# Softmax denominators: GpSimd adds the key tiles first, TensorE multiplies the sum with ones once per step

### What is the reference?

```python
q, k, v = split(layernorm(x) @ w_qkv)        # (4, 512, 512) each, 16 heads of 32
q, k = rope(rmsnorm(q, q_gamma)), rope(rmsnorm(k, k_gamma))
scores = einsum('bhqd,bhkd->bhqk', q, k) / sqrt(32)   # causal mask, NEG = -1e30
attn = softmax(scores, axis=-1)              # exp(s - max) / sum over keys
x = x + (attn @ v) @ w_out
x = x + quant_dequant(layernorm(x)) @ quant_dequant(w_ffn).T   # blocks of 128, e4m3
```

### What was edited?

For steps 3 to 12 the exponentials of key tiles 1, 2 and 3 are added onto those of key tile 0, in place in rows 0 to 3 of `prob`, by six additions on GpSimd (two heads each: 2x384, 2x256 and 2x128 elements per partition). They start once all ten exponentials of the step and its first `pv` chunk are done, and they stand in GpSimd's order at the head of the next step. TensorE waits for all six (`sum_keys`) after the last `pv` chunk, and multiplies the four summed rows with ones. The ones products of the three chunks are left out for these steps. ScalarE's exponentials of the step after wait for the end of the new products instead of chunk by chunk. GpSimd's power of the first layer norm moves behind the additions, and the power of the second one stays ahead of them.

```diff
--- before.py
+++ after.py
@@ -63,6 +63,8 @@
 Q8_AT = (0, 2)
 FFN_AT = (1, 3)
 
+POOL_STEPS = range(3, 13)
+SUM_PARTS = 6
 SCORES_AT = (0, 1, 2, 4, 5, 6, 7, 9, 10, 11, 12)
 MAX_AT = 14
 
@@ -217,6 +219,7 @@
         s_m = sem("shift_loaded")
         s_T = sem("t_scores_done")
         s_exp = sem("exp_done")
+        s_ksum = sem("key_tiles_added")
         s_pv = sem("pv_done")
         s_dt = sem("den_transposed")
         s_dr = sem("den_reciprocal")
@@ -559,8 +562,16 @@
                             mm = pe.matmul(dst[c, kt * P:N], lhs, prob[:, u, lo:lo + N - kt * P],
                                            start=(kt == 0), stop=(last_chunk and n == len(by_kt) - 1),
                                            skip_group_check=True)
-                if True in sums:
+                if True in sums or (s in POOL_STEPS and need != 8):
                     mm.then_inc(s_pv, 1)
+
+            def sum_keys(s):
+
+                pe.wait_ge(s_ksum, SUM_PARTS * (s - POOL_STEPS[0] + 1))
+                for j in range(HG):
+                    mm = pe.matmul(dn[j * HD:(j + 1) * HD, :], ones[:], prob[:, j, :], start=True, stop=True,
+                                   skip_group_check=True)
+                mm.then_inc(s_pv, 1)
 
             def out_proj(p, t, s):
                 if t == 0:
@@ -917,8 +928,11 @@
                             scores(s, hg, SCORES_AT.index(c))
                         if c == MAX_AT:
                             transpose_max(s, hg)
-                    attend(s - 1, (hg - 1) % G, range(4, 8), 8, False, False)
-                    attend(s - 1, (hg - 1) % G, range(8, 10), 10, False, True)
+                    sums = (False,) if s - 1 in POOL_STEPS else (False, True)
+                    attend(s - 1, (hg - 1) % G, range(4, 8), 8, False, False, sums)
+                    attend(s - 1, (hg - 1) % G, range(8, 10), 10, False, True, sums)
+                    if s - 1 in POOL_STEPS:
+                        sum_keys(s - 1)
                     for k in range(5):
                         slot_work(b, hg, k, first, last)
                         t_scores(s, hg, 2 * k, more1)
@@ -928,7 +942,8 @@
                                 pe.wait_ge(s_mneg, s + 1)
                                 keep_warm(sp_[0], 2)
                             attend(s, hg, range(0, 4), 4, True, False, (False,))
-                    attend(s, hg, range(0, 4), 4, False, False, (True,))
+                    if s not in POOL_STEPS:
+                        attend(s, hg, range(0, 4), 4, False, False, (True,))
 
             pe.wait_ge(s_ident, 1)
             for t in range(TT):
@@ -990,7 +1005,7 @@
                 if s == 0 and v == 0:
                     act.wait_ge(s_wlo, G * len(W_PARTS))
                 if s > 0 and v in (0, 4, 8):
-                    act.wait_ge(s_pv, 3 * (s - 1) + v // 4 + 1)
+                    act.wait_ge(s_pv, 3 * s if s - 1 in POOL_STEPS else 3 * (s - 1) + v // 4 + 1)
                 act.activation(prob[:, v, :], tp[v % 2][:], ACT.Exp, scale=SM_SCALE).then_inc(s_exp, 1)
 
             def att_hi(s, hg):
@@ -1740,6 +1755,24 @@
                 pool.wait_ge(s_att_hi, s + 1)
                 pool.tensor_tensor(attT_lo[:, hg, :], att[:], f(attT_hi[:, hg, :]), ALU.subtract).then_inc(s_att_lo, 1)
 
+            def key_sums(s):
+
+                done = SUM_PARTS * (s - POOL_STEPS[0])
+                pool.wait_ge(s_exp, NST * (s + 1))
+                pool.wait_ge(s_pv, 3 * s + 1)
+                for i, h in enumerate((0, 2)):
+                    acc = prob[:, h:h + 2, P:N]
+                    pool.tensor_tensor(acc, acc, prob[:, HG + h:HG + h + 2, 0:N - P], ALU.add).then_inc(s_ksum, 1)
+                for i, h in enumerate((0, 2)):
+                    acc = prob[:, h:h + 2, N // 2:N]
+                    pool.wait_ge(s_ksum, done + i + 1)
+                    pool.tensor_tensor(acc, acc, prob[:, 2 * HG + i, :].rearrange("p (h n) -> p h n", h=2),
+                                       ALU.add).then_inc(s_ksum, 1)
+                for i, h in enumerate((0, 2)):
+                    acc = prob[:, h:h + 2, N - P:N]
+                    pool.wait_ge(s_ksum, done + 2 + i + 1)
+                    pool.tensor_tensor(acc, acc, prob[:, HG + h:HG + h + 2, N - P:N], ALU.add).then_inc(s_ksum, 1)
+
             def ln_power(b):
                 pool.wait_ge(s_var, b + 1)
                 power(ln_rs[:], ln_var[:], s_rs)
@@ -1753,11 +1786,13 @@
                     s = 4 * b + hg
                     if last and hg == 2:
                         return
-                    if hg == 0 and not last:
-                        ln_power(b + 1)
                     half = hg - ffn_from(last)
                     if half == 0 and not first:
                         ffn_power(b - 1)
+                    if s - 1 in POOL_STEPS:
+                        key_sums(s - 1)
+                    if hg == 0 and not last:
+                        ln_power(b + 1)
                     if half in (0, 1) and not first:
                         round_fp8(b - 1, 2 * half)
                         round_fp8(b - 1, 2 * half + 1)
```

### What did one profiled run look like?

How to read it: one execution, slowest core, us unless ns; L and a number is a source line. 1 busy time by engine, 2 the same in 40 slices (tenths; PEclk the granted TensorE clock), 3 DMA queues, 4 the chain that set the end, 5 groups by cost and what they waited for, 6 DMA issues and landing times.

```text
span 510.1 us, 9118 instructions
## 1 busy us (share of the span) xinstructions
PE 469.3 (92%) x3274; PEld 348.0 (68%) x3274; DVE 397.1 (78%) x1029; ACT 223.2 (44%) x477; POOL 279.9 (55%) x197
## 2 busy tenths in 40 slices
PE   0998999999998999998999999998999989899997
PEld 0997667667666877575676867576686865458765
DVE  4899787967899687878794777878765688875783
ACT  2732366355444344443434445353433335354440
POOL 5276817583729182765918191774917259230362
PEclk9999999999999999999999999999999999999999
DMA  8716214423452221404551220404352041602002
GB/s 242 264 35 154 63 43 125 118 50 85 129 129 74 69 58 28 98 8 98 174 174 48 56 69 24 103 1 95 118 149 57 5 97 25 166 22 105 1 1 82
DMA packets 31901, 43.90 MB, mean 86 GB/s; under 512 B 7408, under 2 KB 12400, under 8 KB 31856
## 3 DMA queue, kind: packets, MB, share of 16 engines
q1 hardware_dynamic: 26048, 36.36, 26.5%
q10 hardware_dynamic: 5808, 6.95, 5.0%
HBM read 13.80 MB, written 4.19 MB: 35 GB/s over the span
## 4 chain that ended last, share of the span: by engine, by line
PE 58%; DVE 26%; issue 5%; POOL 4%; ACT 4%; DMA 2%; ACTq 1%; SPq 0%; POOLq 0%; DVEq 0%
PE sp L515 6%; DVE sp L1306 6%; PE gp L485 5%; PE pv L559 5%; PE tp L539 5%; PE gp L486 5%; PE dn L559 5%; PE gp L487 5%; PE tp L534 3%; PE tp L500 2%; ACT prob L994 2%; DVE qkT_lo L1295 2%; PE sp L425 2%; DVE ln_st L1258 2%; PE sp L427 1%
## 5 line engine op out<-in xcount | busy, mean ns | idle before, releaser
L1306 DVE CUSTOM_DVE_ANT_0 sp<-sp,mask_q 128x128 f32<-128x128 f32 (+3 forms) x256 | 121.4, 511 | 41.0 <-PE sp L515 39.5
L994 ACT ACTIVATE prob<-tp 128x512 f32<-128x512 f32 x150 | 83.1, 601 | 69.4 <-PE tp L539 66.9
L485 PE MATMUL gp<-wqkv_hi,hT_hi 128*128 128x384 f32 x248 | 87.6, 353 | 3.2 <-DVE x L1380 1.3
L1710 POOL TENSOR_TENSOR ss<-ss,half_neg 128x32 f32<-128x32 f32 (+1 forms) x17 | 87.9, 5169 | 2.0 <-DVE ss L1547 1.7
L486 PE MATMUL gp<-wqkv_lo,hT_hi 128*128 128x384 f32 x248 | 83.8, 338 | 0.0
L487 PE MATMUL gp<-wqkv_hi,hT_lo 128*128 128x384 f32 x248 | 83.5, 337 | 0.0
L515 PE MATMUL sp<-k_stack,q_stack 96*128 96x128 f32 (+3 forms) x256 | 75.1, 348 | 7.8 <-DVE rowmax L1306 7.3
L1719 POOL TENSOR_TENSOR rot<-qk,rope_c 128x512 f32<-128x512 f32 x30 | 39.0, 1321 | 63.6 <-ACT qk L969 59.7
L539 PE MATMUL tp<-q_stack,k_stack 97*128 97x384 f32 (+2 forms) x240 | 67.7, 361 | 0.0
L969 ACT COPY qk<-gp 128x256 f32<-128x256 f32 x62 | 23.3, 375 | 83.0 <-PE gp L487 80.9
L515 PEld LDWEIGHTS sp<-k_stack,q_stack 96*128 96x128 f32 x256 | 43.5, 189 | 23.6 <-DVE rowmax L1306 22.0
(11 more groups left out here) (253 smaller groups left out, 892.4 us busy)
## 6 DMA issues: line engine op xcount, KB each, us to landing
q_stack<-qkT_hi SPq DMA_DIRECT2D x128, 64.0 KB, 2.0
k_stack<-qkT_hi SPq DMA_DIRECT2D x100, 64.0 KB, 2.0
q_stack<-qkT_lo SPq DMA_DIRECT2D x64, 64.0 KB, 2.0
out<-x SPq DMA_DIRECT2D x16, 256.0 KB, 2.1
k_stack<-qkT_lo SPq DMA_DIRECT2D x48, 64.0 KB, 2.0
x<-in_L_attn_x SPq DMA_DIRECT2D x3, 1024.0 KB, 5.2
xh<-in_L_attn_x ACTq DMA_DIRECT2D x2, 1024.0 KB, 5.7
k_stack<-qkT_hi ACTq DMA_DIRECT2D x28, 64.0 KB, 2.1
```

The source lines that it names most:

```text
L485: pe.matmul(dst, a_hi[:, i, :], w_hi[:, i], start=(i == 0), stop=False)
L994: act.activation(prob[:, v, :], tp[v % 2][:], ACT.Exp, scale=SM_SCALE).then_inc(s_exp, 1)
L1306: ins = dve.tensor_tensor_reduce(out=src, in0=src, in1=mask_q[:, N - w:N], scale=1.0, scalar=NEG, op0=ALU.add, op1=ALU.max, accum_out=m[:, ...
L1710: pool.tensor_tensor(dst, src, half_neg[:].to_broadcast([P, src.shape[-1]]), ALU.pow).then_inc(done, 1)
```

### What were the times without the change?

| | |
|---|---|
| time, median of 3 runs | 513.01 us (512.36 to 513.67) |
| the profiled execution: time, span | 511.95 us, 510.1 us |
| PE busy | 469.3 us, 92% |
| PE weight loads busy | 348.0 us, 68% |
| DVE busy | 397.1 us, 78% |
| ACT busy | 223.2 us, 44% |
| POOL busy | 279.9 us, 55% |
| granted TensorE clock | 0.999 |
| chain that ended last | PE 58%, DVE 26%, issue 5%, POOL 4%, ACT 4% |
| products with ones, 15 steps (`dn`, L559) | 480 matmul records, 40.8 us busy |

### What was predicted before the run?

PE was taken to set the pace of the middle steps, busy some 28.5 us of every 30. 513 - 13 (PE) + 6 (DVE) = 506 us, 505.5 with part of DVE's delay hidden; 500 to 510.5 in 8 of 10 cases.

### Faster or slower?

The edit cost 0.86% of the run time.

The changed kernel took 516.15 us (515.27 to 520.63, 9 runs), the kernel before 512.87 us (512.35 to 513.67, 9 runs on the same chip). The ratio is 1.0086, with a 95% interval of 1.0060 to 1.0111: slower by 3.3 us, where 7.5 us less had been forecast.

The account below looks back on a forecast made before the run.

Parts of the forecast that it names:

- How the additions cost time: In quantising steps, small DVE operations fall into POOL's additions; one took 1.01 us instead of 0.17, ending about with POOL's.
- the holds: Three or so small DVE operations delayed by POOL's additions in each of five quantising steps: 1 to 1.5 us each, 5 to 7 in all.
- The saving: PE's products with ones after the projection and at step end: 2.28 us removed, 0.99 added; 1.3 us a step, 13 over ten.
- 7.7 had been reckoned: POOL's additions of 3072 more elements per partition each step: about 7.7 us, with PE not waiting for the sums.
- The rival given for the other side: DVE and POOL hold each other up; PE waits 3.8 us per quantising step for sums or row maxima: 519 us; slower, 0.09.

### Why was the prediction wrong?

**The main cause.** The six additions that GpSimd got in each of ten steps hold up VectorE, and the hold costs more than TensorE saves. With the additions left out and all else kept (the denominators then lack key tiles 1 to 3), the kernel took 507.48 us instead of 516.15 us; with the additions put alone into the kernel before, it took 520.15 us instead of 512.88 us. So they cost 7.3 to 8.7 us, against a saving of 5.4 us by TensorE's shorter products. Of the 7.3 us up to 1 us may come from TensorE running at its lower clock for a part of step 11. The clock does not make the difference as a whole: the two runs of the changed kernel with a granted clock of 0.997 took 515.61 and 515.69 us, and all four without the additions, 506.17 to 508.04 us, had 0.997 too.

**How the additions cost time: foreseen in kind.** The prediction took it from one row of the trace that a small VectorE operation ends with GpSimd's instruction, and that this matters in the five steps with quantisation. It does: from the first product of scores to the transpose of the row maxima 10.9 us were lost in these five steps (6, 7, 10, 11 and 13), and none in steps 8, 9 and 12, where VectorE has row maxima and subtractions that read PSUM there, and beside them only the statistics of one SBUF input (step 8). Of the 10.9 us, 1.8 us are also there without the additions. In step 10, `f_nm`, with 4 elements per partition, started 0.07 us after the first addition and ended with it, after 1.77 us instead of 0.16 us; beside additions of one head in place of two it took 0.96 us. The 64 row maxima of 512 took 0.67 to 0.73 us, before and after. The Trainium skill, page "SBUF — State Buffer", section "Who interferes with whom", describes such a hold: VectorE and GpSimd share a pair of ports, for which a VectorE instruction with two SBUF inputs contends with a GpSimd instruction that reads SBUF, and one in a two-port mode contends with GpSimd too; whichever is issued first has the pair for its whole instruction, while a VectorE instruction with at most one SBUF input outside those modes does not contend. The trace agrees for the additions. For GpSimd's power it does not: inside one of 5.44 us, an addition of VectorE with two SBUF operands took its usual 1.22 us (last section).

**The size of it: too low.** The prediction put 5 to 7 us on the holds, 1 to 1.5 us in each of the five steps; they cost 7.3 to 8.7 us. It took three or so small operations of the kind of `scl`, and did not name the dearest one: the shift `f_nm` of the second layer norm, which VectorE issues as soon as GpSimd has delivered the power, that is at the very moment at which GpSimd goes on to its longest addition. In step 10 the hold on it was 1.6 us, and with those on `scl`, a scale of the fp8 rounding (0.82 us instead of 0.17), and `y`, the row divided by its scale (0.82 instead of 0.69), that makes 2.4 us, against 2.33 us between the stretch with the additions (16.66 us) and without them (14.33 us). Steps 7 and 11 have no `f_nm`; there `scl` took 1.25 us, `y` 1.39 instead of 0.69 and `mag`, a part of the rounding, 1.06 instead of 0.42.

**The saving: this step failed worst.** The prediction reckoned 1.3 us of TensorE per step, 13 us in all, on the ground that TensorE was busy throughout and no other engine ended a wait in those places. Without the additions the kernel was only 5.4 us faster than before: in the profiled execution the steps got 8.1 us shorter outside the stretches of scores, and these stretches 2.5 us longer. The ones products taken from the end of the step had covered waits that were not visible while they stood there. Timeline of PE at the start of step 11 in the kernel before, where the products with ones lead on to the next step without a wait:

```profile
336.77 0.48 PE L539 MATMUL tp<-q_stack,k_stack 97*128 97x256 f32 x2
337.18 1.07 PE L559 MATMUL dn<-prob,ones 128*32 128x512 f32 x8
338.18 0.44 PE L485 MATMUL gp<-wqkv_hi,hT_hi 128*128 128x384 f32 x1
```

In the changed kernel the next step begins with a wait for VectorE's sum into x, which frees the bank. The starts of step 7 and of step 11:

```profile
225.00 0.41 PE L488 MATMUL gp<-wqkv_hi,hT_hi 128*128 128x384 f32 x1 [0.73 <-DVE x L1388]
```

```profile
340.70 0.28 PE L537 MATMUL tp<-ident_bf,mask_q 128*128 128x256 bf16 x1 [0.32 <-ACT prob L1009]
342.43 0.41 PE L488 MATMUL gp<-wqkv_hi,hT_hi 128*128 128x384 f32 x1 [0.72 <-DVE x L1388]
```

At four step ends (the starts of steps 7, 8, 11 and 12) the distance from the last product of transposed scores to the next step's first projection product shrank from 1.41 us to 1.20 us only, where 1 us had been removed; at the starts of steps 9 and 13 it shrank by 0.8 us, and at the start of step 5 not at all, since the wait for x grew from 1.28 to 2.28 us. Only at the starts of steps 4, 6 and 10 did it fall by the full 1.1 us. At the start of step 4, 0.8 us of that were lost again before the first scores, in a wait for the transfer into `k_stack`, and in steps 6 and 10 the row maxima soon waited for the power `f_rs`. The smaller piece, after the row maxima, was kept: about 0.4 us a step.

**The early start: not foreseen.** TensorE begins steps 6 and 10 1.1 us sooner, but the chain from ScalarE's copy over `attT_lo` to the power `f_rs` on GpSimd does not. VectorE then waits 1.1 us for `f_rs` in the middle of its row maxima, where it had not waited before. With the additions left out the stretches of scores of the five quantising steps took 68.72 us instead of 66.96 us, 1.8 us more, all of it in steps 6 and 10.

**What was right.** The additions took 7.5 us in the steps without quantisation, where 7.7 had been reckoned, and 7.9 to 8.3 us in those with it, where single additions were longer too (the fifth 1.19 us instead of 0.73 in step 10). TensorE never waited for them. The rival given for the other side (TensorE waiting for sums or for row maxima, 3.8 us in each quantising step, 519 us in all) had the right mechanism in its second half, the row maxima, but not the size: 10.9 us in five steps are 2.2 us each.

### What carries over to other kernels?

An engine with 45% idle time is not free if it shares something with the engine that paces the path: list which operations of the pacing engine fall under the new work, and count the smallest ones too, since here an operation on 4 elements took 1.77 us beside an addition of 1.81 us. Work on a chain also hides waits that no row shows; before its duration is counted as saved, look for the next dependence of the instruction behind it, and ask how long before that instruction it was met. If such work is moved, put it where the pacing engine runs only operations that were seen unaffected, as here the steps without quantisation: with the change in five of these steps alone the kernel took 511.59 us against 512.88 us.

### What did the runs show of the hardware?

**Some waits of TensorE were followed by a stretch at the lower clock, others of the same length were not.** The kernel before ran at a granted clock of 0.999 to 1.000, the changed one at 0.990 to 0.997. Windows of the changed kernel in steps 6, 7 and 11 (us, busy time of PE, weight loads, DVE, ACT and POOL, granted clock, DMA share, GB/s):

```profile
202.00:204.00 2.00, 1.86 (x7) 1.46 (x6) 2.00 (x7) 0.00 (x0) 2.00 (x2) 0.51 0.41 98
204.00:206.00 2.00, 2.00 (x9) 2.00 (x8) 2.00 (x6) 0.54 (x2) 1.00 (x2) 0.63 0.42 98
236.00:238.00 2.00, 1.82 (x5) 1.73 (x6) 2.00 (x7) 0.03 (x1) 2.00 (x3) 0.55 0.42 98
238.00:240.00 2.00, 2.00 (x8) 1.81 (x8) 1.36 (x7) 0.51 (x2) 1.54 (x2) 0.60 0.41 97
354.00:356.00 2.00, 1.81 (x9) 1.17 (x8) 2.00 (x7) 0.54 (x2) 1.92 (x3) 1.00 0.42 98
```

About 0.5 is 1.2 GHz, the lower of the two levels, and 1.00 is 2.4 GHz. Ahead of the stretch from 236 us on TensorE had stood for 1.62 us, waiting for a row maximum. It stood for 1.62 us in the same place of step 11, up to 353.61, and the clock stayed at 1.00. With the additions alone it was the other way round: of two waits of 1.65 us, the one in step 7 was followed by no such stretch and the one in step 11 was (0.50 from 356 to 358 us). What it cost differs: step 7, with such a stretch, took 15.03 us from its first scores to the transpose, and step 11, without one, 14.18 us; but steps 6 (with) and 10 (without) took 16.67 and 16.66 us, since VectorE set the pace there anyway. So in this execution it is about 0.9 us of the 3.5 us. The slowest runs of the changed kernel (520.4 and 520.6 us) had a clock of 0.990, but so had one of 517.9 us; how much of their extra time the clock made was not tested.

**Not every GpSimd instruction holds VectorE up for its whole length.** VectorE's addition for the rotary part takes both operands from SBUF, as `f_nm` does, and ran inside GpSimd's power of 5.44 us without growing. Timeline of DVE and of POOL in step 10 of the changed kernel:

```profile
337.84 1.22 DVE L1303 TENSOR_TENSOR rot<-rot,tmp 128x1024 f32<-128x1024 f32 x1
```

```profile
337.48 5.44 POOL L1725 TENSOR_TENSOR ss<-ss,half_neg 128x32 f32<-128x32 f32 x1
```

It started 0.36 us after the power and was done 3.9 us before the power ended. All 15 instances began while such a power ran, and took 1.22 to 1.25 us. The power takes 5.4 us for 32 elements per partition, where an addition takes 1.3 us for 512. That it needs SBUF for a small part of its time only, and so leaves VectorE free, is a guess from these two figures, and was not tried.
